# A spike's input rate fetched by index from DRAM, its chain of small steps moved into the next half, and the closing row additions read from PSUM

## The chip, the cores and the metric

The kernel runs on one core of a Trainium2 chip. The metric is the device time of one launch in microseconds (us), the median of several runs. The engines are TensorE (PE, with its weight loads as PEld), VectorE (DVE), ScalarE (ACT), GpSimd (POOL) and SyncE (SP), which here only issues transfers. Each engine works through its own queue in order, and waits on semaphores that the others raise.

## The reference, cut to what matters

```python
def _L0(inputs, initial_state):                 # x (2, 2048, 512), cond (2, 512)
    rates = relu(inputs) * 0.001
    def step(voltage, rate_t):
        for _ in range(4):
            voltage = voltage + rate_t
            spikes = floor(voltage)
            voltage = voltage - spikes
        return voltage, spikes                  # only the last sub-step's spikes count
    _, all_spikes = scan(step, initial_state, swapaxes(rates, 0, 1))
    return swapaxes(all_spikes, 0, 1) / 0.001

x = x + _L0(x, cond)
x = x + _L1(x, cond, mask, Wq, Wk, Wv, Wt, Wo)
```

`_L1` is an attention of 16 heads whose query is one vector per head and batch, and whose mask is the same in all rows. So its output is one row per batch, which is added to all 2048 rows of that batch.

## The kernel before

**The spikes.** A neuron is one of the 512 columns, and its voltage runs over 2048 time steps. With channels on the 128 partitions, the work is cut into 32 units: 2 batches, 4 chunks of 512 steps, 4 column groups. A unit u is 512 steps of 128 columns. The kernel uses that within a chunk a voltage crosses 1 at most once. Two units make a half, so VectorE runs 16 halves (`half(h)`, h from 0 to 15). For each unit it does the following:

- `scan_path`: a scan over 1024 elements gives the voltage path as if no spike happened. It starts from `vend` of the same columns one chunk earlier (four units back), or from `vinit`.
- `count`: how many steps lie at or past 1, which gives the spike's step (`steps_of(u)`).
- `voltage_before`: picks the voltage just before that step out of the path by a mask over 513 elements and a sum, into `vprev`.
- `rate_at` (L762): picks the rate at that step out of the 512 rates in the same manner, into `rstar`.
- `mark_step`: a one-hot row for the step. `rates_after` (L769, called by `late`): the rates past the step, only where a next chunk follows.

Then a chain of small steps on 128x2 elements, for both units of a half together, walks the four sub-steps of the spiking step: `first_add`, then `wrap` and `next_add` in turn, and `spike_height`. Each needs the result of the one before. `start_bits`, `start_top` and `start_low` (L831) put the left-over voltage where ScalarE finds it. `add_spikes` adds the spikes into `xT`. Halves 6, 7, 14 and 15 belong to the last chunk of a batch, so they have no `late` and no start of a next chunk. A half that hands a voltage on is called carried below.

**What stands around it.** ScalarE's `carry(h)` sums the left-over rates of each unit of the half into `vend` (L537), and the scan two halves later waits for it. ScalarE also makes the rates from the transposed x (`pair_evict`, L521 and L528), moves weights and tiles out of PSUM, and casts the mask (L615). The order on ScalarE, VectorE and TensorE is written out by hand. GpSimd copies a starting voltage per unit (L479) and subtracts at the chunk ends (L485). In `between(h)` VectorE does small pieces of the attention of batch 0.

**The end.** After half 15 and its `last_spikes`, TensorE, ScalarE and VectorE go through the attention of batch 1 (`mid_y` to `mid_z`). Its output row comes out as a matmul into the bank `pS` on all 128 partitions. ScalarE copies it to SBUF (`orow`, L607), and then VectorE adds it to the even tiles of 128 rows (L1009) and GpSimd to the odd ones (L465). SyncE sends rows out as they are ready, and waits for the last of these transfers (`s_out`) before the engines meet at a barrier. A second block follows: each engine loads the verdict whether the shortcuts held for this input, and branches around a general fallback, which doesn't run here. There is then a last barrier.

## Time and profile before

| | |
|---|---|
| median of 3 runs | 272.75 us (272.17 to 275.3) |
| the profiled execution | 273.02 us, its span 271.3 us |
| busy share of the span | DVE 83%, PE 58%, ACT 56%, POOL 22% |
| from 34.64 to 201.55 us (halves 2 to 14) | DVE busy 165.5 of 166.9 us |
| the eight closing additions on DVE and eight on POOL | from 250.0 to 263.5 us |
| the last output landed | at about 265.8 us |

An engine's busy share over the whole span mixes stages with different limits: loading until about 34 us, the halves until about 216 us, then the attention of batch 1, in which the engines take turns, and the closing additions with the output. The span and the launch's time differ by 1.7 us.

### The profile page before, as it was taken

The numbers are of one execution on the slowest core, as the hardware profiler recorded it, in microseconds if no ns is written. First come the engines' busy times: TensorE is split into PE (matmuls) and PEld (weight loads), VectorE is DVE, ScalarE is ACT, GpSimd is POOL, SyncE is SP. The second block draws the span as 40 slices with busy tenths as digits, with TensorE's granted clock in tenths as the row PEclk, the third lists the DMA queues.
The fourth block names the chain that finished last, engine by engine and source line by source line (L and its number), as shares of the span: only waits on it lengthen the run. The fifth ranks groups of instructions, "written<-read, shape, count | busy, mean of one in ns | idle before, by whom it ended". The sixth has DMA issues, their size and how long they took to land.

```text
span 271.3 us, 3608 instructions
## 1 busy us (share of the span) xinstructions
PE 157.0 (58%) x1163; PEld 100.7 (37%) x1163; DVE 224.1 (83%) x537; ACT 150.6 (56%) x217; POOL 60.4 (22%) x87
## 2 busy tenths in 40 slices
PE   3697994682860467267483018573758669997000
PEld 2485864451530244055121007222536246554000
DVE  1999489999999999999999999999999805302960
ACT  4729979789959695744717277827663241112000
POOL 6000000010001363010101000101313099801980
PEclk9995659556596557757759557977557997999755
DMA  5999954300310040050000000000000016440681
GB/s 162 335 404 411 384 183 161 149 2 0 103 53 0 5 152 2 0 157 0 0 0 1 0 0 4 0 1 2 0 0 0 4 66 246 155 157 0 257 314 54
DMA packets 13655, 26.62 MB, mean 98 GB/s; under 512 B 632, under 2 KB 2880, under 8 KB 13120
## 3 DMA queue, kind: packets, MB, share of 16 engines
q1 hardware_dynamic: 13632, 26.35, 26.8%
q8 instruction: 10, 0.16, 0.3%
q14 instruction: 13, 0.11, 0.1%
HBM read 17.96 MB, written 8.39 MB: 97 GB/s over the span
## 4 chain that ended last, share of the span: by engine, by line
DVE 33%; issue 29%; POOL 12%; ACT 11%; PE 7%; DMA 3%; SPq 1%; POOLq 1%; DVEq 1%; ACTq 0%
POOL xn L465 12%; DVE arena L729 11%; DVE arena L769 5%; DVE arena L762 4%; DVE xT L841 3%; ACT arena L537 3%; ACT xn L615 3%; PE pbk L212 3%; DMA xT<-in_L_cond_Wt_dram 3%; ACT arena L521 2%; DVE arena L735 2%; DVE arena L746 2%; ACT xT L528 2%; PE pM L1171 1%; DVE vpre L798 1%
## 5 line engine op out<-in xcount | busy, mean ns | idle before, releaser
L537 ACT ACTIVATE arena<-arena 128x2056 uint8<-128x2056 f32 x24 | 46.0, 1917 | 27.1 <-DVE arena L831 25.9
L729 DVE TENSOR_TENSOR_SCAN arena<-arena,vend 128x1024 f32<-128x1024 f32 x24 | 56.0, 2348 | 4.2 <-ACT arena L537 4.1
L212 PE MATMUL pbk<-ident,xT 128*128 128x128 f32 x192 | 38.2, 355 | 8.7 <-ACT woT L507 3.0
L479 POOL COPY arena<-vend 128x1 f32<-128x1 f32 x24 | 8.7, 361 | 147.8 <-ACT arena L537 147.8
L521 ACT ACTIVATE arena<-pin 128x1024 f32<-128x1024 f32 x32 | 33.0, 1032 | 14.4 <-PE pin L212 14.4
L465 POOL TENSOR_TENSOR xn<-xn,arena 128x512 f32<-128x512 f32 x24 | 33.2, 1421 | 23.8 <-ACT arena L607 23.8
L212 PEld LDWEIGHTS pbk<-ident,xT 128*128 128x128 f32 x192 | 29.5, 183 | 16.0 <-issue 4.6
L212 PE MATMUL pin<-ident,xn 128*128 128x128 f32 x128 | 26.6, 371 | 3.7 <-DMA xn<-in_x_dram 2.4
L212 PEld LDWEIGHTS pin<-ident,xn 128*128 128x128 f32 x128 | 20.6, 192 | 14.8 <-issue 10.5
L755 DVE SCALAR_TENSOR_TENSOR arena<-arena,cnt 128x513 f32<-128x513 f16 x32 | 24.2, 755 | 0.2
L762 DVE SCALAR_TENSOR_TENSOR arena<-arena,cnt 128x512 f32<-128x512 f16 x32 | 23.9, 747 | 0.0
L841 DVE SCALAR_TENSOR_TENSOR xT<-arena,spk,xT 128x512 f32<-128x512 bf16 x32 | 22.6, 749 | 0.6
L729 DVE TENSOR_TENSOR_SCAN arena<-arena,vinit 128x1024 f32<-128x1024 f32 x8 | 18.6, 2345 | 4.0 <-ACT arena L521 4.0
L735 DVE TENSOR_SCALAR_CACHE_REDUCE arena<-arena 128x512 f32<-128x512 f32 x32 | 21.8, 681 | 0.0
L507 ACT COPY xn<-pbk 128x512 f32<-128x512 f32 x32 | 18.0, 590 | 4.3 <-PE pbk L212 3.9
L1048 PE MATMUL pS<-xn,rowsel 128*32 128x512 f16 x32 | 7.6, 626 | 21.1 <-ACT xn L615 21.1
L528 ACT COPY xT<-pin 128x512 f32<-128x512 f32 x32 | 19.0, 594 | 0.0
L769 DVE SCALAR_TENSOR_TENSOR arena<-arena,cnt 128x512 f32<-128x512 f16 x24 | 17.8, 747 | 0.0
L223 PE MATMUL pAP<-xT,U 128*32 128x128 f32 x256 | 13.2, 372 | 5.6 <-DVE xT L841 3.1
L1009 DVE TENSOR_TENSOR xn<-xn,arena 128x512 f32<-128x512 f32 x8 | 12.4, 1616 | 3.5 <-ACT arena L607 3.5
L615 ACT CAST xn<-xn 128x2048 f16<-128x2048 uint16 x8 | 14.9, 1915 | 0.0
L230 PE MATMUL pY<-xn,A_sb 128*32 128x512 f32 x64 | 10.3, 715 | 6.1 <-ACT xn L507 5.4
(133 smaller groups left out, 232.3 us busy)
## 6 DMA issues: line engine op xcount, KB each, us to landing
xn<-in_x_dram SPq DMA_DIRECT2D x7, 1024.0 KB, 7.6
xn<-in_mask_SxS_bk_dram SPq DMA_DIRECT2D x4, 1024.0 KB, 15.7
out_dram<-xn SPq DMA_DIRECT2D x4, 1024.0 KB, 4.3
out_dram<-xn SPq DMA_DIRECT2D x7, 512.0 KB, 2.8
xn<-in_x_dram SPq DMA_DIRECT2D x4, 256.0 KB, 4.0
xT<-in_L_cond_Wt_dram SPq DMA_DIRECT2D x1, 1024.0 KB, 6.9
xT<-in_L_cond_Wq_dram SPq DMA_DIRECT2D x1, 1024.0 KB, 11.7
wk_sb<-in_L_cond_Wk_dram SPq DMA_DIRECT2D x1, 1024.0 KB, 20.3
```

Source lines behind the costliest of these rows:

```text
L212: last = nc.tensor.transpose(dst[:, i * P:(i + 1) * P], s, ident[:, :])
L465: nc.gpsimd.tensor_tensor(xn[:, b * NT + t, :], xn[:, b * NT + t, :], orow, ALU.add).then_inc(s_add, 1)
L521: nc.scalar.activation(rate_of(u).rearrange("p (n two) -> p n two", two=2), pin[u % 2][:, :].unsqueeze(2).to_broadcast([P, CHUNK, 2]), ACT ...
L528: nc.scalar.copy(xT[:, k % SLOTS, g, :], pin[u % 2][:, :]).then_inc(s_xT, 1)
L537: nc.scalar.activation(spilt, rest_of(u).unsqueeze(2).to_broadcast([P, CHUNK + 2, SUB]), ACT.Copy, accum_out=vend[:, u // G, u % G:u % G + ...
L615: nc.scalar.copy(masks_h[:, piece], masks_u[:, piece]).then_inc(s_mcv, 1)
L729: nc.vector.tensor_tensor_scan(path[:, u % 2, 2:PATH], rate_of(u), rate_of(u), begin, ALU.add, ALU.add).then_inc(s_path, 1)
L735: nc.vector.tensor_scalar(path[:, u % 2, 2:PATH:2], path[:, u % 2, 3:PATH:2], 1.0, None, ALU.is_ge, ALU.add, accum_out=steps_of(u)).then_i ...
L755: nc.vector.scalar_tensor_tensor(path[:, u % 2, 0:PATH:2], left[:, 0:CHUNK + 1], steps_of(u), path[:, u % 2, 1:PATH:2], ALU.is_equal, ALU. ...
L762: nc.vector.scalar_tensor_tensor(rate_of(u)[:, 1::2], left[:, 0:CHUNK], steps_of(u), rate_of(u)[:, 0::2], ALU.is_equal, ALU.mult, accum_ou ...
L769: nc.vector.scalar_tensor_tensor(rate_of(u)[:, 1::2], left[:, 0:CHUNK], steps_of(u), rate_of(u)[:, 0::2], ALU.is_lt, ALU.mult).then_inc(s_ ...
L841: nc.vector.scalar_tensor_tensor(xs, hot[:, u % G, 0:CHUNK], spk[:, u % G:u % G + 1], xs, ALU.mult, ALU.add).then_inc(s_x1T, 1)
```

## The change

The rate at the spike's step is no longer found by VectorE's pass over 512 elements. VectorE works out, for a half, where x stands in DRAM at that step (`find_place`, 128x2), GpSimd fetches the 128 numbers of each unit by an indirect transfer (`fetch`, 4 bytes per partition), and VectorE turns them into rates (`rate_there`). The chain of small steps, whose first three members ran at the end of their own half, now runs wholly in the next half. The closing additions of batch 1 are divided anew: VectorE takes 11 tiles and reads the row straight from `pS`, GpSimd takes 5 and reads `orow`, which comes from a second matmul into `pY`. SyncE's wait for the output stands in the second block, behind its load of the verdict.

```diff
@@ helpers
+        place = goods[:, :].bitcast(u32)
+        xstar = rstar[:, :, :].rearrange("p k g -> p (k g)")
+    POOL_EVERY = 3
+        def pool_adds(t):
+            return t % POOL_EVERY == POOL_EVERY - 1
@@ SyncE, end of the first block
-                sp.wait_ge(s_out, 16 * (NC + 1 + NT // 2))
@@ GpSimd
+                def fetch(u):
+                    pool.wait_ge(s_place, u // PAIR + 1)
...
+                    nc.gpsimd.indirect_dma_start(
+                        xstar[:, u:u + 1], None, x_flat, bass.IndirectOffsetOnAxis(ap=place[:, u:u + 1], axis=0),
+                        element_offset=chunk_start(u), bounds_check=CHUNK * D - 1, oob_is_err=False).then_inc(s_got, 16)
+                    unit_start(b, c, u % G)
+                    unit_start(b, c, u % G + 1)
+                    if c == NC - 1:
+                        unit_end(b, u % G)
+                        unit_end(b, u % G + 1)
+                    fetch(u)
+                    fetch(u + 1)
@@ ScalarE
-                    act.wait_ge(s_yp, b + 1)
+                    act.wait_ge(s_yp, B * b + 1)
-                    nc.scalar.copy(orow, pS[:, :]).then_inc(s_orow, 1)
+                    nc.scalar.copy(orow, (pY if b else pS)[:, :]).then_inc(s_orow, 1)
@@ VectorE
-                def rate_at(u):
-                    dve.wait_ge(s_cnt, u + 1)
-                    nc.vector.scalar_tensor_tensor(rate_of(u)[:, 1::2], left[:, 0:CHUNK], steps_of(u),
-                                                   rate_of(u)[:, 0::2], ALU.is_equal, ALU.mult,
-                                                   accum_out=rstar[:, u // G, u % G:u % G + 1]).then_inc(s_rs, 1)
+                def find_place(h):
+                    dve.wait_ge(s_cnt, PAIR * (h + 1))
+                    units = slice(PAIR * h, PAIR * h + PAIR)
+                    nc.vector.scalar_tensor_tensor(place[:, units], cnt[:, h // HALVES % 2, columns(h)], -float(D), colbase[:, columns(h)],
+                                                   ALU.mult, ALU.add).then_inc(s_place, 1)
+                def rate_there(h):
+                    dve.wait_ge(s_got, 16 * PAIR * (h + 1))
+                    nc.vector.tensor_scalar(rstar_of(h), xstar[:, PAIR * h:PAIR * h + PAIR], 0.0, DT, ALU.max,
+                                            ALU.mult).then_inc(s_rs, 1)
@@ VectorE, half(h): the order of the steps
                     scan_path(u)
                     if h:
-                        next_add(h - 1, 1)
+                        rate_there(h - 1)
+                        first_add(h - 1)
+                        wrap(h - 1, 0)
+                        next_add(h - 1, 0)
...
+                    count(u + 1)
+                    find_place(h)
...
-                    rate_at(u + 1)
                     mark_step(u + 1)
+                    late(u)
+                    late(u + 1)
                     between(h)
-                    first_add(h)
-                    late(u)
-                    wrap(h, 0)
-                    late(u + 1)
-                    next_add(h, 0)
-                    wrap(h, 1)
@@ VectorE, end
-                dve.wait_ge(s_orow, B)
-                for t in range(0, NT, 2):
-                    nc.vector.tensor_tensor(xn[:, NT + t, :], xn[:, NT + t, :], orow, ALU.add).then_inc(s_add2, 1)
+                dve.wait_ge(s_yp, B)
+                for t in range(NT):
+                    if not pool_adds(t):
+                        nc.vector.tensor_tensor(xn[:, NT + t, :], xn[:, NT + t, :], pS[:, :],
+                                                ALU.add).then_inc(s_add2, 1)
@@ TensorE, row_sum(b)
+                    if b == B - 1:
+                        nc.tensor.matmul(pY[:, :], same[:, 0:1].to_broadcast([P, P]), row_parts,
+                                         start=True, stop=True).then_inc(s_yp, 1)
@@ SyncE, second block
                 bad = sp.value_load(verdict[0:1, 0:1])
+                sp.wait_ge(s_out, 16 * (NC + 1 + NT // 2))
```

VectorE in the first part of half 3 before, from its first scan (L729) on. `arena` holds the paths and rates, `vpre` and `nvlt` the chain of small steps, and `arena,rstar` is `rate_at`:

```order
L729 SCALAR_TENSOR_TENSOR arena<-arena,vend 128x1024
L798 TENSOR_TENSOR vpre<-rstar,nvlt 128x2
L729 SCALAR_TENSOR_TENSOR arena<-arena,vend 128x1024
L792 SCALAR_TENSOR_TENSOR nvlt<-vpre 128x2
L735 TENSOR_SCALAR arena,cnt<-arena 128x512
L798 TENSOR_TENSOR vpre<-rstar,nvlt 128x2
L755 SCALAR_TENSOR_TENSOR arena,vprev<-arena,cnt 128x513
L792 SCALAR_TENSOR_TENSOR nvlt<-vpre 128x2
L762 SCALAR_TENSOR_TENSOR arena,rstar<-arena,cnt 128x512
```

The same part after, where L765 is the scan, L811 `rate_there`, L824 `first_add`, L771 `count`, and L805 `find_place` (written into `goods`):

```order
L765 SCALAR_TENSOR_TENSOR arena<-arena,vend 128x1024
L811 TENSOR_SCALAR rstar<-rstar 128x2
L824 TENSOR_TENSOR vpre<-vprev,rstar 128x2
L834 SCALAR_TENSOR_TENSOR nvlt<-vpre 128x2
L840 TENSOR_TENSOR vpre<-rstar,nvlt 128x2
L765 SCALAR_TENSOR_TENSOR arena<-arena,vend 128x1024
L834 SCALAR_TENSOR_TENSOR nvlt<-vpre 128x2
L840 TENSOR_TENSOR vpre<-rstar,nvlt 128x2
L771 TENSOR_SCALAR arena,cnt<-arena 128x512
L834 SCALAR_TENSOR_TENSOR nvlt<-vpre 128x2
L840 TENSOR_TENSOR vpre<-rstar,nvlt 128x2
L771 TENSOR_SCALAR arena,cnt<-arena 128x512
```

Four small steps stand between the two scans where one stood, and both counts are done before anything reads them.

GpSimd around the halves before, and then after, where L517 is `fetch`:

```order
L459 MEMSET arena 128x512
L479 COPY arena<-vinit 128x1 x4
L479 COPY arena<-vend 128x1 x10
L485 TENSOR_SCALAR vend<-arena 128x1
L479 COPY arena<-vend 128x1
```

```order
L483 MEMSET arena 128x512
L503 COPY arena<-vinit 128x1 x2
L517 DMA rstar<-in_x_dram,goods 128x1 x2
L503 COPY arena<-vinit 128x1 x2
L517 DMA rstar<-in_x_dram,goods 128x1 x2
L503 COPY arena<-vend 128x1 x2
```

Two indirect transfers stand behind the two copies of each half, 32 in all.

## Rows read from the trace of the kernel before

**Rows 1.** Halves 2 to 14: each engine's busy time in this stretch.
```profile
34.64:201.55 166.91, 90.82 (x635) 54.85 (x636) 165.54 (x415) 115.24 (x156) 19.18 (x35) 0.67 0.11 38
```

**Rows 2.** Timeline of VectorE in half 3: start, duration, line, operation.
```profile
47.69 2.35 DVE L729 TENSOR_TENSOR_SCAN arena<-arena,vend 128x1024 f32<-128x1024 f32 x1
49.95 0.13 DVE L798 TENSOR_TENSOR vpre<-rstar,nvlt 128x2 f32<-128x2 f32 x1
50.01 2.35 DVE L729 TENSOR_TENSOR_SCAN arena<-arena,vend 128x1024 f32<-128x1024 f32 x1
...
52.92 0.16 DVE L798 TENSOR_TENSOR vpre<-rstar,nvlt 128x2 f32<-128x2 f32 x1
53.04 0.75 DVE L755 SCALAR_TENSOR_TENSOR arena<-arena,cnt 128x513 f32<-128x513 f16 x1
...
53.79 0.75 DVE L762 SCALAR_TENSOR_TENSOR arena<-arena,cnt 128x512 f32<-128x512 f16 x1
...
54.46 0.15 DVE L814 TENSOR_TENSOR vtop<-nvlt,top_bits 128x2 int32<-128x2 int32 x1
...
55.47 0.16 DVE L831 SCALAR_TENSOR_TENSOR arena<-nvlt,arena 128x2 f32<-128x2 f32 x1
...
56.27 0.17 DVE L805 TENSOR_SCALAR spk<-vpre 128x2 f32<-128x2 f32 x1
56.47 1.42 DVE L841 SCALAR_TENSOR_TENSOR xT<-arena,spk,xT 128x512 f32<-128x512 bf16 x2
...
58.74 0.16 DVE L782 TENSOR_TENSOR vpre<-vprev,rstar 128x2 f32<-128x2 f32 x1
...
60.51 2.35 DVE L729 TENSOR_TENSOR_SCAN arena<-arena,vend 128x1024 f32<-128x1024 f32 x1
```

**Rows 3.** VectorE at the start of half 2, with its idle time and what ended it.
```profile
34.64 2.35 DVE L729 TENSOR_TENSOR_SCAN arena<-arena,vend 128x1024 f32<-128x1024 f32 x1 [4.13 <-ACT arena L537]
```

**Rows 4.** Timeline of ScalarE from 55 to 69 us.
```profile
55.67 1.92 ACT L537 ACTIVATE arena<-arena 128x2056 uint8<-128x2056 f32 x1 [1.23 <-DVE arena L831]
...
59.68 1.00 ACT L521 ACTIVATE arena<-pin 128x1024 f32<-128x1024 f32 x1
...
68.88 1.92 ACT L537 ACTIVATE arena<-arena 128x2056 uint8<-128x2056 f32 x1
```

**Rows 5.** Timeline of VectorE from the end of half 14 to its last spikes.
```profile
200.80 0.15 DVE L782 TENSOR_TENSOR vpre<-vprev,rstar 128x2 f32<-128x2 f32 x1
...
201.55 2.35 DVE L729 TENSOR_TENSOR_SCAN arena<-arena,vend 128x1024 f32<-128x1024 f32 x1
...
214.63 1.42 DVE L841 SCALAR_TENSOR_TENSOR xT<-arena,spk,xT 128x512 f32<-128x512 bf16 x2
```

**Rows 6.** GpSimd and VectorE beside each other; L465 and L1009 give ns min/median/max.
```profile
88.59 2.24 POOL L485 TENSOR_SCALAR vend<-arena 128x1 f32<-128x1 f32 x1 [2.60 <-DVE arena L729]
...
L465 POOL TENSOR_TENSOR xn<-xn,arena x24: 1265/1278/1771, 216.7 to 261.8; 128x512 f32<-128x512 f32 x24
...
L1009 DVE TENSOR_TENSOR xn<-xn,arena x8: 694/1747/1755, 250.0 to 260.6; 128x512 f32<-128x512 f32 x8
...
228.09 1.02 DVE L987 TENSOR_SCALAR goods<-rstar 128x32 f32<-128x32 f32 x1
```

**Rows 7.** Output transfers: count, size, median us from issue to landing.
```profile
out_dram<-xn SPq DMA_DIRECT2D x4, 1024.0 KB, 4.3
out_dram<-xn SPq DMA_DIRECT2D x7, 512.0 KB, 2.8
```

**Rows 8.** The end: last copy, GpSimd's additions, SyncE's drain, TensorE's last drain.
```profile
249.34 0.59 ACT L607 COPY arena<-pS 128x512 f32<-128x512 f32 x1 [1.22 <-PE pS L1156]
...
250.01 13.46 POOL L465 TENSOR_TENSOR xn<-xn,arena 128x512 f32<-128x512 f32 x8 [13.54 <-ACT arena L607]
...
L371 SPq DRAIN  x1: 7/7/7, 266.0 to 266.0; - x1
...
L1313 PEldq DRAIN  x1: 79/79/79, 271.0 to 271.0; - x1
```

More of the change, by code:

```diff
@@ L145, in spiking_residual_attention @@
         left_ii = path[:, 0, 0:CHUNK + 2].bitcast(i32)
+        col_ii = path[:, 1, 0:G].bitcast(i32)
         mask0 = cut(CHUNK // 4).bitcast(u8)
@@ L171, in spiking_residual_attention, with pool_added @@
         ps_bad = pAP[:, 386:387]
+        def pool_adds(t):
+            return t % POOL_EVERY == POOL_EVERY - 1
+        def pool_added(end):
+            return sum(pool_adds(t) for t in range(end))
         def rate_of(u):
```

73 lines of the change are left out of this document (42 added, 31 removed).

## The prediction, made before the run

> **What bounds the kernel now.** I read the busy times by stretch first. From the first scan of half 2 to the first scan of half 15 VectorE is busy for 165.5 of 166.9 us [rows 1]. Nothing but its own work sets the length of these 13 halves, so what it sheds there counts in full, as long as its partners keep up. The stage before is different. VectorE had waited 4.13 us for ScalarE's sum when half 2 began [rows 3], so time saved in halves 0 and 1 only lengthens that wait: I count nothing for them, and the first fetches have those 4 us and more to come late in. After half 15 the engines take turns on the attention of batch 1, which the change leaves alone. The last stage is the eight additions on each of two engines and the output [rows 8].
>
> **The halves.** Half 3 takes 60.51 - 47.69 = 12.82 us [rows 2]. On VectorE I count from one start to the next, since the durations overlap. All of these lie on the path.
> - Removed: two passes L762, each 54.46 - 53.79 = 0.67 us [rows 2], so -1.34.
> - Added: two steps on 128x2. An independent small step costs about 0.06 us (49.95 to 50.01), one that waits for the step before it 0.20 (56.27 to 56.47) [rows 2].
> - Between the scans one step stood for 0.06 us. Now there are four, of which three wait for the one ahead: 3 x 0.19 + 0.06 = 0.63, so +0.57. Behind the second scan stands a pair of which the second waits: +0.20.
> - Around the counts: before, each count was followed by 0.12 us until its result could be read (52.92 to 53.04) [rows 2], 0.24 in all. Now there is a dependent pair behind the first count (0.26) and one wait plus two small steps behind the second (0.26), so +0.28.
> - The chain's first members at the end of the half go. From L782 to the next scan are 60.51 - 58.74 = 1.77 us, of which two `late` passes are 1.33 [rows 2], so -0.44. `spike_height` is no longer next to `add_spikes`, which waited for it: -0.13.
>
> The sum is -1.34 + 0.57 + 0.20 + 0.28 - 0.44 - 0.13 = -0.86, so a carried half takes 11.96 us. Of the two removed passes a third is given back as semaphore waits. In halves 6, 7 and 14 no `late` hides the chain, and its part at the end costs 201.55 - 200.80 = 0.75 us [rows 5] in place of 0.44, so they save 1.17. Ten carried halves (2 to 5, 8 to 13) and these three give 10 x 0.86 + 3 x 1.17 = 12.1 us.
>
> **What is late next.** ScalarE's sums wait for `start_low` (L831). The first scan of the next half can start 0.20 + 1.92 + 0.19 us later, about 2.3: ScalarE starts 0.20 behind L831 (55.47 to 55.67) [rows 2, 4]. Before, 60.51 - 55.47 = 5.04 us lay between [rows 2]. Now it is two spike additions, a mark and two `late` passes, 3.0 us: still covered, by 0.7. Three places are not. In halves 6 and 14 the two `late` passes are missing, 1.67 us are left (2.07 in half 14 with its piece of attention), and the waits are 0.65 and 0.25. And ScalarE's sums for halves 2 and 3 start at 55.67 and 68.88 with nearly no gap in its work between, 13.2 us apart [rows 4]. Halves now come every 11.96, so the second starts 1.25 late against a cover of 0.7: 0.55. That is -1.45 in all.
>
> **The fetch.** No row of before shows an indirect transfer. GpSimd must issue two one after the other and the numbers must land before `rate_there`, behind the next half's first scan. From `find_place` on that leaves 2.0 us to `start_low`, 3.0 to the half's end and 2.26 for the scan: 7.2 us in a carried half, 5.9 in halves 6, 7 and 14, and 4.2 behind half 15, where no scan follows.
> - Issue, from below: nothing on the path, if the whole fetch is short. From above: 2.24 us, a GpSimd step on 128x1 held up while VectorE scanned [rows 6]. I take 1.3, by the nearest row of a full GpSimd operation, the addition's 1.28 [rows 6].
> - Landing: 1.3 us from the two sizes of row (2.8 less the 1.5 that 512 KB more cost) up to 4.3 for 1 MB [rows 7]. I take 2.1 for 128 numbers.
> - So 0.2 + 2 x 1.3 + 2.1 = 4.9 us, hidden but for 0.7 behind half 15. The upper ends give 0.2 + 2 x 2.24 + 4.3 = 9.0: then a carried half waits 1.8, and all together lose 10 x 1.8 + 3 x 3.1 + 4.8 = 32 us.
> - Queued behind the fetch on GpSimd is only the next half's starting voltage, wanted some 8 us later. On VectorE everything stands behind `rate_there`.
>
> Behind half 15 there are now ten dependent steps, 1.95 us, and before the spikes L841 ended 214.63 + 1.42 = 216.05, 14.5 after the scan at 201.55 [rows 5]. After: `find_place` at 7.0, numbers at 11.9, chain until 13.85, additions until 15.3. That is 0.8 later, so the attention of batch 1 starts 12.1 - 1.45 - 0.8 = 9.9 us earlier.
>
> **The end.** Before, GpSimd's eighth addition ended at 250.01 + 13.46 = 263.47, each taking 1.7 us beside VectorE's 1.75 [rows 6, 8]. The shortest of VectorE's took 0.694, before GpSimd was in its way, and GpSimd's alone 1.27 [rows 6]. With the row in PSUM I take VectorE at 0.62 from start to start: it begins at 249.35, and 11 end at 256.2. If the two still shared their way, eleven would take 11 x 1.55 = 17 us. GpSimd waits for the second matmul, about 1.1 us as the first (ScalarE waited 1.22 for it [rows 8]), and ends its five at 251.1 + 5 x 1.27 = 257.4.
>
> Then the transfers decide. 512 KB more took 1.5 us [rows 7], so 350 GB/s. The second transfer needs GpSimd's first tile, at 252.4, and from there 15 tiles, 3.93 MB, take 11.2 us, and 1.3 for the landing: 264.9. SyncE's wait for them now stands in the second block. From its drain at 266.0 to TensorE's last at 271.0 were 5.0 us of branching [rows 8]. This now starts at about 258 and ends at about 263.4, beside the transfers. I add 0.4 us behind the landing: 265.3 in place of 271.3, so -6.0 us. With transfers at 430 GB/s the branching decides, and the gain is 7.8. If the branches are delayed by the busy transfer engines, it is 5.
>
> **The sum.** 9.9 + 6.0 = 15.9 us off the profiled execution's 273.02, so 257.1. That execution stood 0.27 over the median, so I forecast 256.9 us, some 6% faster.
>
> **The rivals.**
> - *The fetch holds VectorE up (slower).* VectorE's L987, a tensor_scalar on 128x32, took 1.02 us while GpSimd added rows, where steps of this size take 0.16 [rows 2, 6], so such an instruction waits for a GpSimd operation in progress. Behind `find_place` three of this kind follow at once: `spike_height`, `mark_step`, `start_top`. If a fetch shuts them out for its whole length, they wait 0.7 for the first and 1.0 for the second: 1.7 us in each of 14 halves, 24 us, which gives 281. From 15.9 / 14 = 1.1 us per half on the kernel is no faster than before. Against it: a fetch has no tensor to read or write on GpSimd but 128 numbers, and L746 varied only between 0.349 and 0.369 us in this trace beside 48 small GpSimd steps.
> - *The fetch is late.* By the upper ends above, 289. The loss begins at 5.9 us from `find_place`. Slow additions on GpSimd speak for it, the idle GpSimd and the idle transfer queues in this stage against it (11% busy [rows 1]).
> - *The additions don't separate.* VectorE's eleven then end at 266.4, the branching at 272, and the gain at the end is lost: 263.6.
> - *ScalarE becomes the bound.* Each carried half waits 0.5 us more, for instance since a tile move stands in front of a sum: 10 x 0.5, so 262.
>
> The Trainium skill ("SBUF — State Buffer", section "Who interferes with whom") says that GpSimd shares one port pair with VectorE, taken by whoever starts first for the whole instruction: against VectorE's two-port fast modes, and with two SBUF inputs only against GpSimd's reads. By that rule the scan and the masks leave the fetch's writes alone, one SBUF input beside PSUM is free of GpSimd, and only `mark_step` and its like could meet the first rival. The 0.694 and 1.747 us of L1009 and the 1.02 of L987 agree with it.
>
> **How the numbers follow.** The forecast's case, with the sizes above varying, 0.62: it spans 253 (no waits for ScalarE, transfers at 430 GB/s) to 260. ScalarE's bound, additions that don't separate, or a small hold-up by the fetch, 0.21, from 260 to 267. The fetch late or holding VectorE up by about the gain, 0.05, near 272. Clearly slower by one of the first two rivals, 0.10, at 281 and more. Better than 253: 0.02. So the range is 252.5 to 267. A measurement of this kernel tells about 1% from no change: faster 0.84, same 0.05, slower 0.11.
>
> **What would show it.** In the trace of after, a carried half should take about 12.0 us and halves 6, 7 and 14 about 10.3 to 10.9; `rate_there` should not idle in front except after half 15; L746's successor should stay at 0.35 us; VectorE should wait for ScalarE at the scans of halves 5, 7 and 15; VectorE's closing additions should take 0.7 us each and GpSimd's 1.3; and the last output should land at about the branches' end. I'd be wrong first if the issue of a fetch takes over 2 us, or if VectorE's small instructions stretch beside it.

## The result, and the profile after

The changed kernel took 266.0 us (median of 4 executions, 264.41 to 271.08) beside 273.79 for the kernel before on the same chip: a ratio of 0.970, interval 0.960 to 0.979. The 271.08 is an execution in the chip's slower state, which the ratio leaves out. Four executions of the same code in a later job gave 264.88 against 275.19, 0.963 (0.959 to 0.966). The forecast was 256.9 us, 6% off; 3 to 4% came. The time lies in the range of 252.5 to 267, near its upper end, but the gain is about half to two thirds of the one that was worked out (7.8 to 10.3 us where the sum said 15.9).

The profiled execution took 266.2 us with a span of 264.5. The busy times of its page:

```profile
PE 150.5 (57%) x1165; PEld 98.2 (37%) x1165; DVE 204.2 (77%) x508; ACT 149.8 (57%) x217; POOL 88.0 (33%) x119
```

I cut both spans at the same four events: half 2's first scan, half 15's first scan, the end of the last matmul that VectorE's closing additions wait for (SyncE's and GpSimd's work follows it), and the end.

| stage | before | forecast | after |
|---|---|---|---|
| to the first scan of half 2 | 34.64 | 34.64 | 37.95 |
| halves 2 to 14 | 166.91 | 156.26 | 160.12 |
| half 15 to the last matmul's end | 47.8 | 48.6 | 48.6 |
| closing | 22.0 | 16.0 | 17.8 |

So the miss of 9.0 us is 3.3 in the first stage, 3.9 in the halves and 1.8 in the closing. The row for the halves, answering to [rows 1]:

```profile
37.95:198.07 160.12, 79.20 (x625) 48.47 (x621) 153.47 (x390) 112.57 (x154) 46.97 (x60) 0.75 0.10 34
```

The columns are PE, PEld, VectorE, ScalarE and GpSimd busy, the granted clock, DMA share and GB/s. VectorE has 12.1 us less to do (165.54 to 153.47) in a stretch that is only 6.8 us shorter: it now idles for 6.7 us where it idled for 1.4. GpSimd has taken on 28 us, the fetches.

Now VectorE in half 3, answering to [rows 2] (start, duration, line; in brackets idle time and what ended it):

```profile
50.20 2.34 DVE L765 TENSOR_TENSOR_SCAN arena<-arena,vend 128x1024 f32<-128x1024 f32 x1
53.38 0.17 DVE L811 TENSOR_SCALAR rstar<-rstar 128x2 f32<-128x2 f32 x1 [0.84 <-DMA rstar<-in_x_dram,goods]
...
54.09 2.35 DVE L765 TENSOR_TENSOR_SCAN arena<-arena,vend 128x1024 f32<-128x1024 f32 x1
...
59.16 0.35 DVE L782 TENSOR_SCALAR arena<-arena,cnt 128x514 bf16<-128x514 f16 x1
...
61.56 0.39 DVE L782 TENSOR_SCALAR arena<-arena,cnt 128x514 bf16<-128x514 f16 x1
61.87 1.40 DVE L798 SCALAR_TENSOR_TENSOR arena<-arena,cnt 128x512 f32<-128x512 f16 x2
63.19 2.34 DVE L765 TENSOR_TENSOR_SCAN arena<-arena,vend 128x1024 f32<-128x1024 f32 x1
```

The half runs as it was worked out, with one exception: the scan ends at 52.54 and the rate is not there until 53.38. Where it is in time, 2.9 us lie from scan to scan (2.92 to 2.96 in ten halves; 3.04 in half 15, and in half 7 where another run has its rate in time), here 3.89. The same shows in half 7 (4.37) and half 9 (3.42). VectorE waited for a rate five times, 6.2 us in all. The longest of these waits, 2.93 us, is for the rate of half 0, in half 1, where the first loads still run; the other four are those of halves 3, 7 and 9 and the one behind half 15. The index and the two fetches of half 2 show the path, and then those of half 15:

```profile
DVE rstar L811 <- DMA rstar<-in_x_dram,goods: 6.2, 5, 2.9
```

```profile
45.01 0.16 DVE L805 SCALAR_TENSOR_TENSOR goods<-cnt,colbase 128x2 uint32<-128x2 f32 x1
```

```profile
45.96 1.02 POOL L517 DMA_INDIRECT rstar<-in_x_dram,goods  x1 [5.68 <-DVE goods L805]
47.29 1.38 POOL L517 DMA_INDIRECT rstar<-in_x_dram,goods  x1 [0.30 <-DVE arena L791]
...
207.58 1.13 POOL L517 DMA_INDIRECT rstar<-in_x_dram,goods  x1 [0.30 <-issue]
```

```profile
205.22 0.16 DVE L805 SCALAR_TENSOR_TENSOR goods<-cnt,colbase 128x2 uint32<-128x2 f32 x1
...
210.13 0.17 DVE L811 TENSOR_SCALAR rstar<-rstar 128x2 f32<-128x2 f32 x1 [0.81 <-DMA rstar<-in_x_dram,goods]
```

From `find_place` to the first fetch 0.95 us, the fetches 1.02 and 1.38 with 0.31 between; the second ends at 48.67 and its numbers are there at 53.36, 4.7 later. Behind half 15, where nothing else is on the queues, 208.71 to 210.13 is 1.4, and the whole path from 205.22 to 210.13 is 4.91 us (forecast 4.9). That the sum came out is in part luck: the start was put at 0.2 us and took 0.95, the gap of 0.30 between the two was not in it, and the landing was put at 2.1. What differs in halves 3, 7 and 9 is seen in the last column, GB/s, first of half 3's stretch, then half 4's, where the rate was in time, then half 7's and 9's:

```profile
45.00:53.40 8.40, 4.66 (x44) 3.50 (x43) 7.54 (x19) 6.72 (x8) 3.79 (x4) 0.70 0.68 251
58.50:65.50 7.00, 1.84 (x16) 1.61 (x16) 7.00 (x16) 5.05 (x6) 3.59 (x4) 0.90 0.01 1
96.00:103.00 7.00, 6.13 (x52) 3.82 (x48) 5.25 (x12) 5.68 (x7) 3.06 (x5) 0.60 0.43 152
119.00:126.60 7.60, 6.39 (x61) 4.32 (x57) 7.20 (x14) 5.12 (x10) 3.02 (x4) 0.79 0.42 140
```

SyncE's 1 MB loads (Wo and the chunks of batch 1) pass through there. The packets of each queue (number of packets, MB, share of the 16 engines' time) show what they do to a fetch; q1 has the loads, q0 the fetches. Of the fetches of half 6, from 98.8 to 101.9 us and then from 101.9 to 102.4:

```profile
q1 hardware_dynamic: 468, 0.96, 86.3%
```

```profile
q1 hardware_dynamic: 54, 0.08, 41.7%
q0 software_dynamic: 32, 0.00, 4.4%
```

The second fetch was issued by 98.74, but none of its packets moved in the next 3.1 us; they moved when the load came to its end. On quiet queues they moved within 1.1 us behind the issue, as those of half 3 did, by 63.0 behind 61.85. In half 9 all but two of the packets went with the load, and these two 0.9 us behind it.

The closing, answering to [rows 8] and [rows 7]:

```profile
246.70 6.67 DVE L1053 TENSOR_TENSOR xn<-xn,pS 128x512 f32<-128x512 f32 x11 [2.92 <-PE pS L1201]
247.42 10.55 SPq L442 DMA_DIRECT2D out_dram<-xn  x9
...
248.22 6.16 POOL L489 TENSOR_TENSOR xn<-xn,arena 128x512 f32<-128x512 f32 x5 [15.22 <-ACT arena L643]
```

```profile
L442 SPq DMA_DIRECT2D out_dram<-xn x9: 350/662/1266, 247.4 to 256.7; - x9
```

```profile
L391 SPq DRAIN  x1: 129/129/129, 258.0 to 258.0; - x1
```

```profile
L1366 SPq COMPARE_BRANCH  x1: 45/45/45, 261.9 to 261.9; - x1
```

```profile
L1521 PEldq COMPARE_BRANCH  x1: 4418/4418/4418, 259.7 to 259.7; - x1
```

```profile
L1361 PEldq DRAIN  x1: 13/13/13, 264.2 to 264.2; - x1
```

And TensorE's branch in the kernel before:

```profile
L1472 PEldq COMPARE_BRANCH  x1: 4053/4053/4053, 266.9 to 266.9; - x1
```

The additions separated as forecast: 6.67 / 11 = 0.61 us each for VectorE, 6.16 / 5 = 1.23 for GpSimd. The last output had landed by 261.9, where SyncE's wait ended, 15.2 us behind the last matmul (forecast 15.6). But the kernel ended 2.6 us later. What ended last is TensorE's branch around the fallback. It began at 259.7, 2.2 us before SyncE's wait was over, so it doesn't stand behind the transfers but runs beside them. It began there because the second block opens only when SyncE has issued its last store and drained, at 258.0, and because TensorE's load of the verdict then took 1.19 us. Before, the drain came at 266.0, this load took 0.49 and the branch 4.05. From SyncE's drain to TensorE's last drain are 6.2 us in place of 5.0.

### The profile page after: what moved, and what is told of

It reads as the page before. It is cut to its first block and busy times, and to the rows that moved or that the text cites. A ratio compares the mean times of both kernels' runs of the same rounds, so it can differ in the third digit from the quotient of the medians.

```text
span 264.5 us, 3646 instructions
## 1 busy us (share of the span) xinstructions
PE 150.5 (57%) x1165; PEld 98.2 (37%) x1165; DVE 204.2 (77%) x508; ACT 149.8 (57%) x217; POOL 88.0 (33%) x119
## 5 line engine op out<-in xcount | busy, mean ns | idle before, releaser
L517 POOL DMA_INDIRECT rstar<-in_x_dram,goods x32 | 38.1, 1189 | 94.7 <-DVE goods L805 89.9
L765 DVE TENSOR_TENSOR_SCAN arena<-arena,vend 128x1024 f32<-128x1024 f32 x24 | 56.3, 2347 | 7.9 <-issue 7.7
L229 PE MATMUL pbk<-ident,xT 128*128 128x128 f32 x192 | 33.6, 323 | 15.5 <-ACT woT L542 7.5
L229 PEld LDWEIGHTS pbk<-ident,xT 128*128 128x128 f32 x192 | 25.6, 164 | 21.7 <-ACT woT L542 7.7
L489 POOL TENSOR_TENSOR xn<-xn,arena 128x512 f32<-128x512 f32 x21 | 26.2, 1287 | 19.5 <-ACT arena L643 19.5
L229 PEld LDWEIGHTS pin<-ident,xn 128*128 128x128 f32 x128 | 21.7, 199 | 14.7 <-issue 11.1
L503 POOL COPY arena<-vend 128x1 f32<-128x1 f32 x24 | 11.4, 476 | 38.1 <-ACT arena L573 38.1
L765 DVE TENSOR_TENSOR_SCAN arena<-arena,vinit 128x1024 f32<-128x1024 f32 x8 | 18.7, 2343 | 4.1 <-ACT arena L557 4.1
L771 DVE TENSOR_SCALAR_CACHE_REDUCE arena<-arena 128x512 f32<-128x512 f32 x32 | 21.7, 680 | 0.0
L798 DVE SCALAR_TENSOR_TENSOR arena<-arena,cnt 128x512 f32<-128x512 f16 x24 | 16.8, 737 | 0.0
L240 PE MATMUL pAP<-xT,U 128*32 128x128 f32 x256 | 12.2, 351 | 5.0 <-DVE U L950 3.7
L247 PE MATMUL pY<-xn,A_sb 128*32 128x512 f32 x64 | 9.4, 658 | 6.1 <-ACT xn L542 5.4
L240 PEld LDWEIGHTS pAP<-xT,U 128*32 128x32 f32 x256 | 9.2, 142 | 8.2 <-issue 5.3
```

Of the source, the lines that this page charges most:

```text
L229: last = nc.tensor.transpose(dst[:, i * P:(i + 1) * P], s, ident[:, :])
L240: last = nc.tensor.matmul(pAP[slab(t), 0:P], U[:, g, b, :], xT[:, slot, g, t * P:(t + 1) * P], start=(g == 0), stop=(g == G - 1))
L489: nc.gpsimd.tensor_tensor(xn[:, b * NT + t, :], xn[:, b * NT + t, :], orow, ALU.add).then_inc(s_add, 1)
L517: nc.gpsimd.indirect_dma_start(xstar[:, u:u + 1], None, x_flat, bass.IndirectOffsetOnAxis(ap=place[:, u:u + 1], axis=0), element_offset=ch ...
L765: nc.vector.tensor_tensor_scan(path[:, u % 2, 2:PATH], rate_of(u), rate_of(u), begin, ALU.add, ALU.add).then_inc(s_path, 1)
L771: nc.vector.tensor_scalar(path[:, u % 2, 2:PATH:2], path[:, u % 2, 3:PATH:2], 1.0, None, ALU.is_ge, ALU.add, accum_out=steps_of(u)).then_i ...
```

## The experiments

Ratios are to the kernel before, run in the same job. The first job asked which part gives what.

**The changed kernel again**, code unchanged.

> The changed kernel once more, nothing altered. It asks what belongs to the change and what to one execution. In its first trace half 2 began at 37.95 us and not at 34.64, since TensorE's 32 small matmuls ahead of it took 6.99 us in place of 4.04. Theory A (chance of the execution): half 2 begins anywhere between 34.5 and 38. Theory B (the fetches of halves 0 and 1 slow the loading stage): half 2 begins at 37.5 to 38.5 again. Both: 265 to 266 us; VectorE idles in front of the rates of halves 2, 6, 8 and 15 by 0.8, 1.3, 0.4 and 0.8 us again, if these waits belong to the schedule.

264.88 us, 0.963 (0.959 to 0.966). Half 2 began at 37.72, halves 2 to 14 took 158.93, with the rate late in half 3 (by 0.3) and half 7 (1.3), not in half 9. Whether a fetch is late hangs on when a load passes.

**The chain moved, without the fetch.** The product passes over 128x512 come back, one per unit:

```
-                    fetch(u)
-                    fetch(u + 1)
...
+                    rate_at(u)
...
+                    rate_at(u + 1)
```

> The fetch undone, the rest of the change kept: VectorE's two passes over 512 rates are back, the index arithmetic and the indirect transfers are gone, the chain of small steps stays in the next half. Theory A (the fetch saves 0.95 us per half where it lands in time, and the moved chain alone costs): a carried half takes 12.02 + 1.34 - 0.4 = 12.95 us, 0.1 more than before, no wait in front of the chain's first addition, and the kernel takes 273.8 + 1.5 - 4.2 (closing) = 271 us. Theory B (the move of the chain is itself a gain, the fetch a wash): 12.4 us per half and under 267 us.

271.66 us, 0.985 (0.979 to 0.992), which includes the new closing. A carried half took 12.95 us, as worked out, against 12.82 before. Moving the chain gains nothing by itself, it costs 0.13 us; the halves' gain is the two removed passes. Half 2 began at 37.58 with no fetch in the kernel, so a first stage of this length needs no fetch.

**The closing of before, the rest changed.**

```
-                        nc.vector.tensor_tensor(xn[:, NT + t, :], xn[:, NT + t, :], pS[:, :],
-                                                ALU.add).then_inc(s_add2, 1)
+                    nc.vector.tensor_tensor(xn[:, NT + t, :], xn[:, NT + t, :], orow, ALU.add).then_inc(s_add2, 1)
```

> The halves of the change, but the closing additions, the second matmul and SyncE's wait as before. Theory A (the closing is worth 4.2 us, as the two traces' stretches from the last matmul to the end differ, 22.0 and 17.8): 266 + 4.2 = 270 us, additions on both engines 1.55 to 1.75 us each again. Theory B (the closing gives its forecast 6.0, and the first trace was unlucky): 272 us.

267.99 us, 0.974 (0.971 to 0.977). Its closing took 22.4 us, and both engines were slow again:

```profile
247.28 12.38 DVE L1052 TENSOR_TENSOR xn<-xn,arena 128x512 f32<-128x512 f32 x8 [3.54 <-ACT arena L643]
247.33 13.45 POOL L489 TENSOR_TENSOR xn<-xn,arena 128x512 f32<-128x512 f32 x8 [14.31 <-ACT arena L643]
```

That is 1.55 us from start to start for VectorE with both inputs in SBUF, 0.61 with the row in PSUM.

**The new closing alone**, in the kernel before.

> The kernel before with the new closing alone. Theory A: 273.8 - 4.2 = 269.6 us, the stretch from the last matmul to the end 17.8 us, SyncE's issues of output stretched beyond 0.37 us each. Theory B: 273.8 - 6.0 = 267.8. Half 2 begins near 34.6 us, if the late start in the changed kernel belongs to the fetches.

269.9 us, 0.983 (0.978 to 0.988); its closing took 17.5 us.

The second job asked why the rate comes late, and why the first stage differs.

**Loads held back** until the fetches have landed:

```
+                sp.wait_ge(s_got, 16 * PAIR * 3)
                 sp.dma_start(wstage, w_rows(wo)).then_inc(s_wo, 16)
...
+                    sp.wait_ge(s_got, 16 * PAIR * (3, 5, 7, 9)[c])
                     load_x(1, c)
```

> The changed kernel, with SyncE's five loads behind the halves (Wo and the four chunks of batch 1's x) held until the fetches of halves 2, 2, 4, 6 and 8 have landed. Nothing else differs. Theory A (a fetch lands late exactly where a 1 MB load runs beside it): VectorE no longer idles in front of the rates of halves 2, 6 and 8, half 3 takes 12.0 us in place of 12.3 to 13.0, half 7 10.5 to 11 in place of 12.0, half 9 12.2, and the kernel gains 2.5 to 3 us. Theory B (the fetch is late for the step in front of it on GpSimd, or for the missing late passes in half 6): half 7 stays at 12.0 and nothing is gained.

The late rates were gone: VectorE waited for none in halves 2 to 15, half 3 took 12.04 us and half 7 10.66. Yet the time was 265.67 us, 0.974 (0.966 to 0.982), no better than without. Half 15 began at 193.25, 3.4 us sooner than in the repeat of the changed kernel, and 4.4 us were given back behind that. The trace of VectorE, GpSimd and TensorE shows the first part of them:

```profile
208.15 7.06 POOL L491 TENSOR_TENSOR xn<-xn,arena 128x512 f32<-128x512 f32 x5 [4.26 <-ACT arena L645]
208.29 3.33 DVE L885 SCALAR_TENSOR_TENSOR xT<-arena,spk,xT 128x512 f32<-128x512 bf16 x2
211.68 1.94 PE L240 MATMUL pAP<-xT,U 128*32 128x128 f32 x32 [4.24 <-DVE xT L885]
```

The halves had become so short, and this rate came 1.95 us late, that GpSimd began its row additions of batch 0 just ahead of VectorE's last two spike additions. These took 3.33 us in place of 1.41, and everything of batch 1 waits for them. By the rule of the Trainium skill ("SBUF — State Buffer", section "Who interferes with whom") a VectorE instruction with two SBUF inputs contends with a GpSimd instruction that reads SBUF; the spike addition is one, and the 3.33 against 1.41 agree.

These additions are 1.9 us of the 4.4, and the later rate is another 0.95 (1.95 for 1.00 in the repeat). The other 1.7 are in the attention of batch 1, 33.8 us from the last spike addition to the first closing addition where the repeat has 32.1. TensorE had stood waiting for the additions, and from 211 to 215 us its granted clock was 0.50, the lower of its two levels, where the repeat has 1.00:

```profile
211.00:215.00 4.00, 3.32 (x39) 2.83 (x40) 0.63 (x1) 0.35 (x2) 4.00 (x4) 0.50 0.01 5
```

This execution shows one thing more. Half 2 began at 34.22, as early as the prediction had it, but lasted 13.96 us and not 12.25: the scan of half 3 waited for ScalarE's sums. On the way to that wait, in order of time, stand VectorE's wait for the rate of half 0, TensorE's 32 matmuls on `tpd`, which VectorE writes at the end of half 1, and ScalarE's wait for the transposes behind them:

```profile
21.00 0.17 DVE L813 TENSOR_SCALAR rstar<-rstar 128x2 f32<-128x2 f32 x1 [2.74 <-DMA rstar<-in_x_dram,goods]
```

```profile
31.07 7.00 PE L1231 MATMUL pM<-tpd,xT 128*128 128x8 f32 x32 [3.07 <-DVE tpd L946]
```

```profile
40.97 1.02 ACT L559 ACTIVATE arena<-pin 128x1024 f32<-128x1024 f32 x1 [4.74 <-PE pin L229]
```

```profile
48.18 2.35 DVE L767 TENSOR_TENSOR_SCAN arena<-arena,vend 128x1024 f32<-128x1024 f32 x1 [1.62 <-issue]
```

VectorE wrote `tpd` at 30.77 us, in the kernel before at 28.53. In the changed kernel, where half 2 began at 37.95, the rate of half 0 was as late (2.93) and the scan of half 3 waited for nothing. In three of the four later runs that begin half 2 by 35.45 it waits, by 0.7 to 2.1 us. So a short first stage is worth less to the changed kernel than to the one before, by what no run takes apart.

**More loads.** Three more loads of 1 MB, issued at `find_place` of halves 3, 4 and 5:

```
+                        sp.wait_ge(s_place, h + 1)
...
+                        sp.dma_start(wk_sb[:, :, :], w_rows(wk)).then_inc(s_wk, 16)
```

> The changed kernel with the 1 MB load of Wk done three times more, each started when half 3, 4 or 5 has found its places; nobody needs the data. Theory A: the fetches of halves 3, 4 and 5, which landed in time in both traces, now land late, and VectorE idles 0.3 to 1.5 us in front of each of their rates. Theory B: no new idle time there. The rest as before, so 1 to 4 us longer.

One execution, 263.86 us. No rate was late in halves 4 to 6, though the first of these loads ran beside the second fetch of half 3 (59.29 to 60.67) and its rate was wanted at 64.27. The packets, from 60.7 to 61.5 us and then from 61.5 to 62.2:

```profile
q1 hardware_dynamic: 160, 0.33, 105.0%
```

```profile
q1 hardware_dynamic: 67, 0.10, 39.5%
q0 software_dynamic: 64, 0.00, 6.3%
```

Here too the fetches moved only as the load came to its end, 1.4 us behind the issue, and that was in time. The other two loads ended 1.3 us behind the issue or sooner. In the changed kernel's half 3 two loads ran on for 4.1 us behind it (48.67 to 52.77), and in half 7 the load went on until 102.3, behind an issue that ended at 98.74. My theory that any load beside a fetch makes it late fell. The packets show that the fetch is held up there too, and its last packets go with the last of the load or behind them; what decides is when that is, against a rate that is wanted 3.6 to 4.4 us behind the issue in a carried half and 2.9 behind half 6. The run tested no load that ends between 1.4 us and this limit.

**TensorE warmed.** Eight transposes into an unused bank ahead of the first real ones:

```
+                for _ in range(8):
+                    nc.tensor.transpose(pbk[0][:, 0:P], ident[:, :], ident[:, :])
```

> The changed kernel with eight dummy transposes on TensorE while it would wait for Wt, at about 9.8 to 11.4 us. In four traces with the new halves TensorE gave 6 matmuls per us until about 31 us, and half 2 began at 37.6 to 38.1; in two with the old halves it gave 12 per us from 16 us on, and half 2 began at 34.6 and 35.4. Theory A (whether TensorE speeds up at 16 us hangs on the work it had before, and on chance): with the gap filled the 32 matmuls take 4.0 us in place of 6.9, and half 2 begins at about 35. Theory B (the order of VectorE's halves does it): they take 6.9 again.

262.02 us, 0.956 (0.950 to 0.963). Half 2 began at 35.29.

**The kernel before again.**

> The kernel before once more. Its profiled execution had a span of 271.3 us, while the others run beside it had 272.8 to 274.3. Theory A (its first trace was a lucky one in the loading stage): half 2 begins at 36 to 38 us, the halves take what they took, and the span is 273 to 274.5. Theory B: half 2 begins at 34.6 again.

One execution, 275.01 us; half 2 began at 38.21, not at 34.64, and all later halves had the lengths of the first trace. The first stage itself differs, in the 32 small matmuls at its middle. Of before, of this repeat, and of the changed kernel:

```profile
L1171 PE MATMUL pM<-tcol,xT x32: 251/251/353, 15.8 to 19.5; 128*128 128x2 f32 x32
```

```profile
L1171 PE MATMUL pM<-tcol,xT x32: 352/352/372, 16.2 to 22.9; 128*128 128x2 f32 x32
```

```profile
16.34 6.99 PE L1219 MATMUL pM<-tcol,xT 128*128 128x2 f32 x32 [0.67 <-ACT xT L542]
```

They took 4.04 us in the first and 6.99 in the other two, with no wait between them. The windows of before and of the repeat, from 15.8 to 19.8 us, record 32 against 17 matmuls and a granted clock of 0.91 against 1.00, so the record of the clock doesn't explain it:

```profile
15.80:19.80 4.00, 3.96 (x32) 3.95 (x32) 3.97 (x10) 0.00 (x0) 0.00 (x0) 0.91 1.07 417
```

```profile
15.80:19.80 4.00, 3.56 (x17) 3.56 (x17) 3.97 (x9) 0.39 (x1) 0.00 (x0) 1.00 1.07 423
```

The third job took up the gain given back and two small waits.

**GpSimd's tiles later**: 4, 7, 10, 13, 15 in place of 2, 5, 8, 11, 14.

```
-            return t % POOL_EVERY == POOL_EVERY - 1
+            return t in (4, 7, 10, 13, 15)
```

> The changed kernel with GpSimd's five tiles of the closing additions at 4, 7, 10, 13 and 15 in place of 2, 5, 8, 11 and 14; nothing else. GpSimd starts its additions some 1.5 us after VectorE (248.2 against 246.7 in the changed kernel's trace), and the store that needs tile 2 waits for it. Theory A (GpSimd's late start costs at the front of the closing): the stretch of 249 to 251 us, which moved 101 GB/s, fills up, and the closing (last matmul's end to the span's end, 17.5 to 17.8 in three traces with the new closing) falls to about 17.0, the time by 0.5 to 0.8 us. Rival B (the closing is bound by SyncE's issues, one after another at 0.35 to 1.27 us each, and by what follows them): no change in the closing, 17.5 to 17.8.

262.21 us, 0.956 (0.950 to 0.962). The closing took 16.9 us, so theory A. SyncE's drain came 10.5 us behind the last matmul in place of 11.3, and TensorE's branch ended last again. The time fell by more than these 0.9 us, about 2 (a ratio of 0.956 for the 0.963 of the repeat), but the two intervals overlap.

**The casts split** around the carry of chunk 3.

```
-                convert_masks(1)
                 carry(3)
...
+                convert_masks(1, (1,))
```

> The changed kernel with ScalarE's two casts for the second mask taken apart: one before the carry of chunk 3 and one after it; nothing else. The prediction put 0.55 us on VectorE's wait at the start of half 5's first scan, behind ScalarE (the traces show 0.74: half 4 lasts 12.79 where 12.05 is the length without that wait). If ScalarE's order is the cause, half 4 lasts 12.05 and the time falls by 0.7 us against the changed kernel (ratio to before about 0.960, where the changed kernel has 0.963 to 0.970). Rival: ScalarE is short of time there and not only out of order; then half 4 falls and half 5 or 6 grows by as much, and the time stays.

264.38 us, 0.970 (0.963 to 0.977), no gain. Half 4 fell to 12.02 us, and half 5 grew to 14.17. ScalarE and TensorE show why:

```profile
75.19 1.88 ACT L651 CAST xn<-xn 128x2048 f16<-128x2048 uint16 x1
80.10 1.02 ACT L557 ACTIVATE arena<-pin 128x1024 f32<-128x1024 f32 x1 [3.03 <-PE pin L229]
```

```profile
77.12 1.89 PE L1094 MATMUL pS<-xn,rowsel 128*32 128x512 f16 x8 [8.57 <-ACT xn L651]
```

The second cast now stood behind two sums; TensorE waited 8.57 us for it, and ScalarE then 3.03 for TensorE.

**Held loads, and GpSimd's additions held** until the last spike addition:

```
+                    if b == 0:
+                        pool.wait_ge(s_x1T, UNITS)
                     pool.wait_ge(s_orow, b + 1)
```

> The kernel with the loads held back until the fetches had landed, and besides GpSimd's additions of batch 0 held until VectorE's last spike addition. In the run without this hold, halves 3, 7 and 9 were 1, 1.3 and 0.5 us shorter and half 15 began 3.4 us sooner than in the repeat of the changed kernel, but the last two spike additions took 3.33 us beside GpSimd's additions in place of 1.41, TensorE waited 4.24 us for them, and the time was no better (265.67 against 264.88). Theory A (the gain was given back by the two engines' meeting): the two additions take 1.41 again, the last one ends 1.9 us sooner and the time is about 263.0 to 263.7. Rival B (the lost time is elsewhere, TensorE's or the closing): the additions take 1.41, but the time stays at 265 to 266.

261.91 us, 0.956 (0.949 to 0.963); halves 2 to 14 took 157.30. Against the held loads alone (0.974) that is near 5 us, over twice what the additions explain, while the two profiled spans differ by 2.2; the rest is not explained. The additions were back at their price and the next matmuls came 1.9 us sooner:

```profile
208.29 1.42 DVE L887 SCALAR_TENSOR_TENSOR xT<-arena,spk,xT 128x512 f32<-128x512 bf16 x2
209.76 1.94 PE L240 MATMUL pAP<-xT,U 128*32 128x128 f32 x32 [2.56 <-DVE xT L887]
```

The rate behind half 15 was late by 2.19 us here, and by 1.95 in the run without the hold, where all others show 0.64 to 1.00, with only 6 and 7 GB/s moved meanwhile. The four later kernels with the same held loads show 0.64 to 0.86, so holding the loads is not the cause. This stays open.

**All together**, the split casts too.

> The changed kernel with all that has paid or should: eight transposes ahead of the first real ones, the loads of Wo and of batch 1's x held back until the fetches have landed, the split casts, the hold on GpSimd's additions of batch 0, and GpSimd's tiles at 4, 7, 10, 13 and 15. From the run with the transposes alone (262.02): minus 1.0 (half 3), 1.6 (half 7), 0.7 (half 4), 0.5 (closing) gives 258.2. If a part of this is given back (the rate after half 15 landing later, the loads becoming late for TensorE), 259.5 to 261; if the held loads make a new wait, over 262.

261.77 us, 0.957 (0.953 to 0.962), 3.6 us above the sum: half 5 took 14.37, 2.3 longer, as in the run of the split casts, and half 2 13.05 for 12.25.

The last job asked what bounds the closing, and made the sum without the split.

**Stores from two engines.** ScalarE issues every second one:

```
-                for t0 in [0] + list(range(1, NT, 2)):
+                for t0 in [0] + list(range(3, NT, 4)):
...
+                for t0 in range(1, NT, 4):
...
+                    act.dma_start(out_t[1, :, t0:t1, :], xn[:, NT + t0:NT + t1, :]).then_inc(s_out, 16)
```

> The changed kernel with every second store of batch 1's rows issued by ScalarE, which has nothing left to do there, in place of SyncE; nothing else. In the changed kernel SyncE issues nine stores one after another, at 0.35 to 1.27 us each, the last ends 11.3 us after the last matmul, and only then can the branching of the second block begin. Theory A (SyncE's queue of issues sets the branching's start, and with it the end): the last issue of each engine ends about 9 to 10 us after the last matmul and the closing falls from 17.8 to 16 to 17 us, a gain of about 1. Rival B (the issues are slow because the transfer queues are full, whoever issues them): each engine's issues stretch to twice the length, the last still ends at about 11.3, and the closing stays at 17.5 to 17.8.

264.5 us, 0.964 (0.958 to 0.971). SyncE's drain came 8.5 us behind the last matmul in place of 11.3, so its issues had set the drain. But the closing was 17.8 as before. SyncE's drain, the barrier behind it, TensorE's branch and SyncE's:

```profile
L391 SPq DRAIN  x1: 128/128/128, 253.8 to 253.8; - x1
```

```profile
L391 POOLq EVENT_SEMAPHORE  x2: 17/17/17, 255.8 to 255.9; - x2
```

```profile
L1527 PEldq COMPARE_BRANCH  x1: 5518/5518/5518, 257.3 to 257.3; - x1
```

```profile
L1372 SPq COMPARE_BRANCH  x1: 45/45/45, 260.7 to 260.7; - x1
```

The second block opened 2.1 us behind the drain (253.8 to 255.9) where the changed kernel took 0.3, and TensorE's branch took 5.52 us where it took 4.42, 4.05 before. So 1.8 and 1.1 us of the 2.8 were lost again. The wait for the outputs ended at 260.7, 15.35 behind the last matmul, and TensorE's last drain came at 262.9. Barrier, load and branch are all longer where stores are in flight, and longest here; that the stores are the cause fits these traces, and no run separates it. Neither theory had it whole: A was right on the issues, B on the closing.

**All without the split**, with the transposes.

> The kernel that joined all edits, without the split casts, which cost 2.1 us in half 5. Halves 2 to 14 should then take 157.3 us as in the run with held loads and held additions (192.97 - 35.67), and the closing 16.8. From its 261.91 minus 0.9 for the tiles: 261.0; if the eight transposes also save something in the first stage, 259.5 to 260.5. Rival: the first stage or the rate behind half 15 takes it back, 261.9 or more.

259.07 us, 0.945 (0.939 to 0.951): the best, 6 to 7 us under the changed kernel. This execution had a first stage of 33.95 us, of which the scan of half 3 gave 1.63 back.

**The same from two engines.**

> As the kernel without the split casts, and ScalarE issues every second store. If the two queues pay in the changed kernel (theory A of that run), another 0.5 to 1.5 us off: 259.0 to 260.5. With GpSimd's tiles moved, the transfers have all landed 13.5 us after the last matmul and the branching alone sets the end (16.8), so the gain should be at least as large here as in the changed kernel. If the queues are full whoever issues, no difference from the kernel before it.

259.15 us, 0.944 (0.939 to 0.949). No difference; the closing was 17.0 against 16.9, with SyncE's drain at 8.2 us behind the last matmul in place of 10.5.

**The same without the transposes.**

> The same as the kernel with two queues but without the eight transposes ahead of the first real ones. Theory A (the transposes keep TensorE fast in the first stage): the 32 small matmuls take about 7.0 us where the others show 4.0 to 5.5, half 2 starts 1 to 3 us later, and the time is 1 to 2 us longer. Rival B (whether that stage is fast is chance of the execution): no difference in the medians of the timed executions within their spread of about 1 us.

260.97 us, 0.951 (0.943 to 0.959). The 32 matmuls took 4.40 us, no 7.0, so this trace doesn't bear theory A out; the medians lie 1.8 apart with intervals that overlap. Over all traces, half 2 began between 33.95 and 35.45 in the four kernels with the transposes and between 34.22 and 38.21 in the fourteen without them, nine of which are above 36.7. That they help is likely and not settled.

## Why the prediction was partly wrong

**The halves' arithmetic was right to about 0.1 us in most halves.** A carried half without a wait takes 12.03 us (forecast 11.96), halves 6 and 14 take 11.30 and 11.33 (forecast, with their waits, 11.29 each), and half 7, once its rate is in time, 10.66 (10.43). ScalarE is late at half 5's first scan by 0.74 us (forecast 0.55), at half 7's by 0.50 (forecast 0.65), and at half 15's by about 0.1 (forecast 0.25), so halves 6 and 14 came out in part by small errors that cancel. The ten steps behind half 15 put its end 0.8 later, as forecast. VectorE's `mark_step` beside a second fetch took 0.39 us in place of 0.35 (once 0.64), so the first rival (VectorE held up, 281) did not happen, and neither did the third (the additions separated).

**The step that failed in the halves is the landing.** The prediction put "2.1 for 128 numbers" and called the fetch "hidden but for 0.7 behind half 15", against the late rival by "the idle transfer queues in this stage". The landing is 1.4 us when the queues are quiet. Where a load goes on behind the issue it is 4.2 to 4.7, at and above the upper end that I had written down (4.3) but weighed by the stage's mean of 11% busy. The queues are idle in the mean and full at 46 to 53, 99 to 102 and 121 to 125 us. The waits in halves 3, 7 and 9 cost 0.95, 1.33 and 0.49 us, 2.8 together; with the loads held back they are gone. Another 0.3 is half 4 with ScalarE's wait, 0.2 is half 7, and 0.6 are hundredths in the others. The prediction also gave the first fetches "those 4 us and more to come late in". That of half 0 came 2.9 us late, which cost nothing behind a first stage of 37.95 us, but stood ahead of a wait of 1.62 in half 3 where that stage took 34.22.

**The closing was mis-sized, 6.0 against 4.2 to 4.6.** The terms of the additions and of the transfers were right (377 GB/s where 350 was taken, landing at 15.2 for 15.6). The step that failed is the branching, which the prediction let start "at about 258", end "at about 263.4, beside the transfers", and drop out of the sum behind a landing at 264.9. It runs beside them, as forecast, but it ends last. Counted from the last matmul, SyncE's drain came at 11.3 us in place of 8.7, since the issue of a store took up to 1.27 us, and barrier, load and branch took 6.2 us in place of 5.0. Together that is 17.5 us, against a landing at 15.2. The prediction's own aside, "If the branches are delayed by the busy transfer engines, it is 5", is the case that came, with 4.2 to 4.6. Taking the issues apart brought the drain forward and gained nothing, since the barrier and the branch grew by as much.

**The first stage was taken as fixed.** The trace of before that the sum was made against had 34.64 us there, the repeat 38.21. The working subtracted savings from an execution whose first stage was 3.6 us shorter than that of its repeat, and 1 to 2 us below the medians of the later jobs in its total. This is 3.3 us of the miss in this pair of traces. A first stage of 34.64 would not have given all of it back, as the wait of half 3 shows. Why TensorE takes 7 us there in most executions and 4 in some is not settled; the change has no part in it, since the repeat of before and the kernel without the fetch show it too. The Trainium skill ("TensorE: Matmul & The Clock Gate", "Part 1: The HAM clock gate") says that the number of slow matmuls at a start varies from run to run of one kernel. The two traces of before vary in kind like that, but their recorded clock does not bear it out: the slow 32 matmuls have the higher one.

The stage from half 15 to the last matmul came out at its forecast, 48.6 us, by some luck. The traces of before and after both have a stretch of 4 us in the attention of batch 1 at a granted clock of about 0.6 (0.58 from 224 to 228 us, and 0.64 from 220 to 224), and take 33.3 us from the last spike addition to the end of the last matmul. Twelve of the eighteen traces take 31.9 to 32.3 there, the repeats of both kernels among them.

The direction held, and the removed passes gave what was worked out. The forecast was 9 us too low. The range held, but not for its reasons: the chance of 0.21 for 260 to 267 was given to a bound by ScalarE, to additions that don't separate and to a small hold-up by the fetch, and what came were late rates in three halves, the branching and the first stage.

## What to carry to other kernels

A step that waits for a small transfer is judged by the traffic at that moment, not by the stage's mean: put each large load of the trace beside each place where the small one will be in flight, and hold the loads back where they meet. When work is moved beside a transfer to hide it, price when that work can start and how long it takes beside the transfer, and take the later of the two ends: here the branching, counted as hidden, ended 2.3 us behind the landing. When a stage gets shorter, look at which two engines now meet: here 1.9 us of the gain were given back by GpSimd's additions starting under VectorE's last two. Take the trace of before twice before a sum is built on one of its stages.

## What the runs showed of the hardware

- An indirect fetch of 128 numbers took GpSimd 1.02 to 1.38 us, started 0.95 us behind its index, and landed 1.4 us behind its end, or 4.2 to 4.7 under a 1 MB load. Under a load its last packets moved about when the load's last did (half 6's second fetch: none from 98.8 to 101.9 us, 32 from 101.9 to 102.4).
- SyncE's issue of a 512 KB store took 0.35 us with the queues empty and up to 1.27 with them full (9 in a row, 377 GB/s). ScalarE's took 0.38 to 0.51 beside them.
- TensorE's branch around the fallback took 3.89 to 4.09 us with no stores in flight, 4.23 to 4.53 with SyncE's stores still moving, and 4.63, 4.67 and 5.52 in the three kernels where two engines had issued them.
- From the drain of the first block to the first of the second, 0.9 us in the kernel before, 2.0 with SyncE's stores in flight, and 3.8 to 4.1 where two engines had issued them.
- Matmuls of 128x128 by 128x2 went at 8 per us in some executions and at under 5 in others, same kernel and same place.
